# Attention in steps of two key tiles, with context and softmax sums on column groups of the array

**Profile.** One profiled execution on the slowest core, in us unless ns is written; L12 is line 12 of the kernel. 1 busy time (PEld: TensorE's weight loads), 2 busy tenths in 40 slices (PEclk: granted clock), 3 DMA queues, 4 the chain that ended last, 5 costly groups with the idle time before them and its releaser, 6 DMA issues.

```text
span 3424.0 us, 49187 instructions; the slowest of 8 cores (3396.6 to 3424.0 us)
## 1 busy us (share of the span) xinstructions
PE 3289.1 (96%) x16548; PEld 1497.3 (44%) x16548; DVE 1631.6 (48%) x2072; ACT 1089.1 (32%) x1893; POOL 241.0 (7%) x279
## 2 busy tenths in 40 slices
PE   4799999999999998999999999999999999999999
PEld 2444444444444442444444444444444444444444
DVE  5455556565665654223555555455555544541111
ACT  2367677677777777200000000000000000000000
POOL 1011111111111110000000000000000001110000
PEclk9899999999999999999999999999999999999999
DMA  7465545454645563223544444434444447775453
GB/s 192 109 144 129 131 135 147 125 145 127 168 136 128 147 173 102 81 63 128 178 168 166 168 166 170 158 114 138 141 133 131 140 131 220 222 229 150 147 153 118
DMA packets 236211, 500.87 MB, mean 146 GB/s; under 512 B 112320, under 2 KB 130368, under 8 KB 214976
## 3 DMA queue, kind: packets, MB, share of 16 engines
q1 hardware_dynamic: 103584, 374.50, 33.2%
q0 software_dynamic: 25488, 58.21, 9.2%
q10 hardware_dynamic: 106896, 65.03, 7.3%
HBM read 459.90 MB, written 56.10 MB: 151 GB/s over the span
## 4 chain that ended last, share of the span: by engine, by line
PE 89%; DMA 4%; DVE 3%; issue 2%; ACT 1%; SPq 1%; DVEq 0%; ACTq 0%
PE px L808 35%; PE po L828 17%; PE ring L703 12%; PE ring L723 7%; PE psc L772 6%; PE ring L708 5%; PE sc L753 5%; DMA qs<-qe 2%; DMA xs<-x 1%; DMA gch<-w 1%; ACT expb L607 1%; SPq L379 1%; PE po L839 1%; PE ring L711 1%; DVE gacc L1034 1%
## 5 line engine op out<-in xcount | busy, mean ns | idle before, releaser
L808 PE MATMUL px<-XNT,wb 128*128 128x512 bf16 x5632 | 1216.0, 379 | 1.2 <-DVE small L1071 1.2
L808 PEld LDWEIGHTS px<-XNT,wb 128*128 128x128 bf16 x5632 | 551.0, 98 | 665.7 <-issue 1.7
L607 ACT ACTIVATE expb<-sc,small 128x512 bf16<-128x512 f32 (+3 forms) x1280 | 719.5, 626 | 325.0 <-PE sc L753 292.1
L703 PE MATMUL ring<-XNT,Wqk 128*128 128x512 bf16 x2048 | 523.9, 387 | 3.8 <-DVE small L884 2.5
L633 ACT ACTIVATE sgb<-px 128x512 f32<-128x512 f32 x176 | 105.3, 598 | 1290.1 <-PE px L808 1290.1
L1057 DVE TENSOR_TENSOR hidb<-sgb,px 128x512 bf16<-128x512 f32 x176 | 121.1, 688 | 574.0 <-PE px L808 573.9
L772 PE MATMUL psc<-expb,V 128*128 128x512 bf16 (+3 forms) x1280 | 348.5, 353 | 19.4 <-DVE expb L1000 12.7
L828 PE MATMUL po<-w3a,hch 128*128 128x512 bf16 x1408 | 305.7, 380 | 3.8 <-DVE w3a L969 3.8
L828 PE MATMUL po<-w3b,hch 128*128 128x512 bf16 x1320 | 285.1, 379 | 0.0
L708 PE MATMUL ring<-Wv,XNT 128*128 128x256 bf16 x2048 | 269.3, 277 | 8.3 <-DVE small L884 8.3
L703 PEld LDWEIGHTS ring<-XNT,Wqk 128*128 128x128 bf16 x2048 | 170.3, 99 | 237.8 <-issue 88.2
(11 more groups left out here) (75 smaller groups left out, 1799.3 us busy)
## 6 DMA issues: line engine op xcount, KB each, us to landing
gch<-w SPq DMA_DIRECT2D x176, 512.0 KB, 4.6
stg<-w SPq DMA_DIRECT2D x88, 1024.0 KB, 7.1
g<-w SPq DMA_DIRECT2D x44, 1024.0 KB, 5.2
hch<-hid_sc SPq DMA_DIRECT2D x64, 704.0 KB, 5.3
hid_sc<-hidb ACTq DMA_DIRECT2D x176, 128.0 KB, 3.3
w3s<-w SPq DMA_DIRECT2D x88, 256.0 KB, 3.1
w3s<-w POOLq DMA_DIRECT2D x88, 256.0 KB, 6.4
xs<-x SPq DMA_DIRECT2D x16, 1024.0 KB, 8.6
```

Source lines behind the costliest of these rows:

```text
L607: e.activation(expb[t % 3][:, h * 512:h * 512 + 512 - off], sc[t % 2][:, h * 512:h * 512 + 512 - off], AF.Exp, bias=negm[p % 2][:, h:h + 1 ...
L703: ins = e.matmul(ps[:, :], Wqk[a % 2][:, c:c + 128], XNT[:, (b * DT + m) * 512:(b * DT + m) * 512 + 512], start=first, stop=last)
L808: ins = e.matmul(pp[u % 4][:, :], wb[i % 4][:, dt * 128:(dt + 1) * 128], XNT[:, (lb * DT + dt) * 512:(lb * DT + dt) * 512 + 512], start=(d ...
```

**Timings so far.**

| | before |
|---|---|
| time, median of 3 runs | 3426.45 us |
| the profiled execution's own time | 3425.99 us |
| its span, slowest core | 3424.0 us (cores from 3396.6) |
| TensorE busy | 3289.1 us, 96% of the span |
| VectorE busy | 1631.6 us, 48% |
| ScalarE busy | 1089.1 us, 32% |
| GpSimd busy | 241.0 us, 7% |
| TensorE, context products (line 772) | 348.5 us, 1280 of them |
| TensorE, score products (line 753) | 231.5 us, 1280 of them |
| ScalarE, exponentials (line 607) | 719.5 us, 1280 of them |

**Computes.**

```python
xn = layernorm(x)                         # x: 8 x 2048 x 2048
q, k, v = rope(xn @ wq.T + bq), rope(xn @ wk.T + bk), xn @ wv.T + bv   # 32 heads of 64
attn = softmax(where(causal, q @ k.T / 8, -inf))
s = (attn @ v) @ wo.T + bo
g = silu((sigmoid(xn @ Q(w1).T) * (xn @ Q(w2).T)) @ Q(w3).T)           # 5632 hidden
out = x + s * g
# Q(w) = clip(round(w / (mean(|w|) + 1e-8)), -1, 1)
```

**Patch.** A step now takes two key tiles (20 steps in a pair, 320 in all). The scores of a head for both tiles lie side by side in one PSUM tensor, and one exponential covers them. The two heads' context products have 64 stationary columns each and write the two partition halves of one bank. The sums are products of their own with 32 columns of ones, four for each key tile: two heads by two halves of 256 queries, each on 32 partitions of a second bank. One copy takes context and sums to SBUF. Ln and Exp run on 128 x 256 sums in place, and eight DMAs for each block spread the reciprocals to the partitions and queries of the context, which one multiply then scales. Scores are issued one step (two tiles) ahead, and there are two buffers of exponentials; copied sums and reciprocals have two buffers each. V loses its columns of ones. The fill is placed in the same order over the 20 steps.

```diff
-    expb = [AT(f"expb{i}", [128, 1024], BF16, O_EXP + 2048 * i) for i in range(3)]
-    cs = AT("cs", [128, 1024], F32, O_CS)
-    rr = AT("rr", [128, 512], F32, O_R)
+    expb = [AT("expb0", [128, 2048], BF16, O_EXP), AT("expb1", [128, 2048], BF16, O_V1 + 16384)]
+    cs = [AT(f"cs{i}", [128, 768], F32, O_EXP + 4096 + 3072 * i) for i in range(2)]
+    rr = [AT("rr0", [128, 512], F32, O_R), AT("rr1", [128, 512], F32, O_V1 + 20480)]
...
-    STEPS = [(p, qb, kt) for p in range(NPR) for qb in range(QB) for kt in range(4 * qb + 4)]
+    STEPS = [(p, qb, kp) for p in range(NPR) for qb in range(QB) for kp in range(2 * qb + 2)]
...
+    def keys(t):
+        qb, kp = STEPS[t][1], STEPS[t][2]
+        offs = [max(0, 2 * kp + j - 4 * qb) * 128 for j in range(2)]
+        second = 256 if kp == 2 * qb + 1 else 512
+        return [(2 * kp, offs[0], 0), (2 * kp + 1, offs[1], second)], second + 512 - offs[1]
...
+        def spread(b):
+            e.wait_ge(a_r, 2 * (b + 1))
+            if b >= 2:
+                e.wait_ge(v_cx, b - 1)
+            for h in range(2):
+                for half in range(2):
+                    g = 2 * h + half
+                    for i in range(2):
+                        e.dma_start(out=rr[b % 2][h * 64 + i * 32:h * 64 + i * 32 + 32, half * 256:half * 256 + 256],
+                                    in_=cs[b % 2][g * 32:g * 32 + 32, 512:768]).then_inc(d_rr[b % 2], 16)
...
-            e.activation(rr[0:64, :], cs[64:128, 0:512], AF.Ln, scale=2.0 ** 52).then_inc(a_r, 1)
-            e.activation(rr[64:128, :], cs[0:64, 512:1024], AF.Ln, scale=2.0 ** 52).then_inc(a_r, 1)
-            e.wait_ge(a_r, 3 * b + 2)
-            e.activation(rr[:, :], rr[:, :], AF.Exp, bias=rsc[:, :], scale=-1.0).then_inc(a_r, 1)
+            e.wait_ge(v_cs, b + 1)
+            s = cs[b % 2][:, 512:768]
+            e.activation(s, s, AF.Ln, scale=2.0 ** 52).then_inc(a_r, 1)
+            e.wait_ge(a_r, 2 * b + 1)
+            e.activation(s, s, AF.Exp, bias=rsc[:, :], scale=-1.0).then_inc(a_r, 1)
...
                 for h in range(2):
                     e.wait_ge(p_sc, 2 * t + h + 1)
-                    if t >= 3:
-                        e.wait_ge(p_av, 2 * (t - 3) + h + 1)
-                    e.activation(expb[t % 3][:, h * 512:h * 512 + 512 - off],
-                                 sc[t % 2][:, h * 512:h * 512 + 512 - off], AF.Exp,
+                    if t >= 2:
+                        e.wait_ge(p_av, t - 1)
+                    e.activation(expb[t % 2][:, h * 1024:h * 1024 + w], sc[h][:, 0:w], AF.Exp,
                                  bias=negm[p % 2][:, h:h + 1], scale=0.125).then_inc(a_ex, 1)
...
         def scores(t):
-            if t >= 2:
-                e.wait_ge(a_ex, 2 * (t - 1))
-            for h in range(2):
-                e.matmul(sc[t % 2][:, h * 512:h * 512 + 512 - off],
-                         kT[p % 2][h * 64:h * 64 + 64, kt * 128:kt * 128 + 128],
-                         qT[p % 2][h * 64:h * 64 + 64, qb * 512 + off:qb * 512 + 512],
-                         start=True, stop=True).then_inc(p_sc, 1)
+            if t >= 1:
+                e.wait_ge(a_ex, 2 * t)
+            for j, (kt, off, at) in enumerate(keys(t)[0]):
+                for h in range(2):
+                    ins = e.matmul(sc[h][:, at:at + 512 - off],
+                                   kT[p % 2][h * 64:h * 64 + 64, kt * 128:kt * 128 + 128],
+                                   qT[p % 2][h * 64:h * 64 + 64, qb * 512 + off:qb * 512 + 512],
+                                   start=True, stop=True)
+                    if j == 1:
+                        ins.then_inc(p_sc, 1)
...
         def context(t):
-            for h in range(2):
-                if kt == 0 and p + qb > 0:
-                    e.wait_ge(v_cs, 2 * (p * QB + qb) - 1 + h)
-                c = (kt * 2 + pl) * 192 + h * 64
-                e.matmul(psc[:, h * 512 + off:h * 512 + 512], V[g % 2][:, c:c + 128],
-                         expb[t % 3][:, h * 512:h * 512 + 512 - off],
-                         start=(kt == 0), stop=(kt == 4 * qb + 3)).then_inc(p_av, 1)
+            if kp == 0 and b >= 1:
+                e.wait_ge(v_cs, b)
+            for (kt, off, at) in keys(t)[0]:
+                for h in range(2):
+                    c = (kt * 2 + pl) * 128 + h * 64
+                    e.matmul(psc[h * 64:h * 64 + 64, off:512], V[g % 2][:, c:c + 64],
+                             expb[t % 2][:, h * 1024 + at:h * 1024 + at + 512 - off],
+                             start=(kt == 0), stop=(kt == 4 * qb + 3))
+            for (kt, off, at) in keys(t)[0]:
+                for h in range(2):
+                    for half in range(2):
+                        c0, c1 = max(off, half * 256), half * 256 + 256
+                        if c0 < c1:
+                            r, s = (2 * h + half) * 32, 512 - half * 256
+                            ins = e.matmul(psc[r:r + 32, s + c0:s + c1], ones_b,
+                                           expb[t % 2][:, h * 1024 + at + c0 - off:h * 1024 + at + c1 - off],
+                                           start=(kt == 0), stop=(kt == 4 * qb + 1 + 2 * half))
+            ins.then_inc(p_av, 1)
...
-        scores(0)
-        scores(1)
         for t in range(NT):
-            if t + 2 < NT:
-                scores(t + 2)
+            if t + 1 < NT:
+                scores(t + 1)
             for (item, m0, m1) in CHUNK[t]:
                 run_item(item, m0, m1)
             context(t)
...
-            e.tensor_tensor(ctxo[qb][0:64, :], cs[0:64, 0:512], rr[0:64, :], ALU.mult).then_inc(v_cx, 1)
-            e.tensor_tensor(ctxo[qb][64:128, :], cs[64:128, 512:1024], rr[64:128, :], ALU.mult).then_inc(v_cx, 1)
+            e.tensor_tensor(ctxo[qb][:, :], cs[b % 2][:, 0:512], rr[b % 2][:, :], ALU.mult).then_inc(v_cx, 1)
...
+            if t - 1 in BLK_END:
+                b = BLK_END[t - 1]
+                e.wait_ge(p_av, t)
+                if b >= 2:
+                    e.wait_ge(v_cx, b - 1)
+                e.tensor_copy(cs[b % 2][:, :], psc[:, 0:768]).then_inc(v_cs, 1)
```

More of the change, by code:

```diff
@@ L70, in build_nc @@
     X_SZ = DT * L * 2
-    V_SZ = 2 * LT * 192 * 2
-    O_XNT = (TOP - (X_SZ + 4 * V_SZ + 94208)) // 64 * 64
+    V_SZ = 2 * LT * 128 * 2
+    O_XNT = (TOP - (X_SZ + 143360)) // 64 * 64
     O_V0 = O_XNT + X_SZ
-    O_V1 = O_V0 + 2 * V_SZ
-    O_WQK = O_V1 + 2 * V_SZ
+    O_V1 = O_V0 + 24576
+    O_WQK = O_V1 + 24576
     O_WV = O_WQK + 16384
@@ L92, in AT @@
         return nc.alloc_sbuf_tensor_at(n, sh, dt, offset=off)
-    cst = SB("cst", [128, 320], BF16)
+    cst = SB("cst", [128, 352], BF16)
     ones_f = SB("ones_f", [128, 128], F32)
@@ L106, in build_nc @@
     st6 = [small[:, 48:72], small[:, 72:96]]
[L107 removed]
+    tri, ident, bones, ones_b = cst[:, 0:128], cst[:, 128:256], cst[:, 256:320], cst[:, 320:352]
     XNT = AT("XNT", [128, DT * L], BF16, O_XNT)
[L112 removed]
+    V = [AT("V0", [128, 2 * LT * 128], BF16, O_V1), AT("V1", [128, 2 * LT * 128], BF16, O_V1 + V_SZ)]
     xs = [AT("xs0", [128, D], F32, O_V0), AT("xs1", [128, D], F32, O_V0 + 8192),
@@ L178, in build_nc @@
     d_ctx = [SEM(f"d_ctx_st{i}") for i in range(QB)]
+    d_rr = [SEM("d_recip0"), SEM("d_recip1")]
     d_wo = [SEM("d_wo0"), SEM("d_wo1")]
@@ L189, in build_nc @@
     d_xob, d_sob, d_out = SEM("d_xob"), SEM("d_sob"), SEM("d_out")
-    v_ms, g_ms = SEM("v_memsets"), SEM("g_memsets")
+    v_ms = SEM("v_memsets")
     v_st, a_sd, v_rs, v_xc = SEM("v_stats"), SEM("a_std"), SEM("v_rstd"), SEM("v_centred")
@@ L213, in build_nc @@
     MK = [0]
-    for (p, qb, kt) in STEPS:
-        MK.append(MK[-1] + (1 if kt >= 4 * qb else 0))
-    BLK_END = {t: p * QB + qb for t, (p, qb, kt) in enumerate(STEPS) if kt == 4 * qb + 3}
+    for (p, qb, kp) in STEPS:
+        MK.append(MK[-1] + (1 if kp >= 2 * qb else 0))
+    BLK_END = {t: p * QB + qb for t, (p, qb, kp) in enumerate(STEPS) if kp == 2 * qb + 1}
+    LAST = {b: t for t, b in BLK_END.items()}
+    def keys(t):
[3 more added lines that the diff above has]
+        return [(2 * kp, offs[0], 0), (2 * kp + 1, offs[1], second)], second + 512 - offs[1]
     NMM = {"q": DT, "k": DT, "v": 2 * DT, "o": DT, "n": 2, "m": 1, "g": 1}
@@ L287, in build_nc @@
         if g < NSG:
-            inside[(("v", g, vt + 2), 6)] = ("n", P, 2)
-            inside[(("v", g, vt + 2), 18)] = ("n", P, 3)
+            inside[(("v", g, vt + 1), 6)] = ("n", P, 2)
+            inside[(("v", g, vt + 1), 18)] = ("n", P, 3)
             inside[(("v", g, vt + 3), 4)] = ("m", P, 0)
-            fill(p * SPP, qk + [("v", g, vt + j) for j in range(VT // 2)], inside, SPP - p % 2)
+            fill(p * SPP, qk + [("v", g, vt + j) for j in range(VT // 2)], inside, SPP)
         else:
-            fill(p * SPP, qk, inside, 27)
-            for b, t in ((2, 32), (3, 33)):
+            fill(p * SPP, qk, inside, 13)
+            for b, t in ((2, 15), (3, 16)):
                 short = new_item("n", P, b)
@@ L297, in build_nc @@
```

(112 more changed lines are left out.)

20 lines of the change are left out of this document (4 added, 16 removed).

**After the run.** Slower: a run takes 1.0% more time than it did.

The change made the kernel 1.0% slower: the ratio to the kernel before is 1.0102, with a 95% interval of 1.0079 to 1.0125. The forecast was 3372 us, in a range of 3300 to 3450; the profiled execution took 3460.74 us against 3425.99 us before. (The ratio compares undisturbed runs; the median of all four runs of after, 3817.26 us, has runs in it in which one die ran at a lower clock, and is not used.)

The account below looks back on a forecast made before the run. TensorE was taken to bound the attention. Two key tiles falling from 1.70 to about 1.48 us save about 3.5 us a head pair, 55 us over 16 pairs, giving 3372 us, between 3300 and 3450.

Parts of the forecast that it names:

- The step's price: Attention products and changeovers of a full step of two key tiles: about 1.48 us against 1.70, saving 0.22.
- the rival that I named: Full steps: eight sum products run serially or expose weight loads, 0.65 us more each, about 3520 us; no separate chance given.
- The sum over a pair: Attention, 12 full and 8 diagonal steps per head pair: about 3.5 us saved a pair, 55 us in all.
- So the sum is TensorE's: Attention stretch, 700 to 850 us: TensorE, busy 146.82 of 150 us, is the bound, so its work sets the time.
- The one wait that I did go through: Scores wait for all exponentials of the step before: 2.5 us or less against some 3.1 of fill and context, mostly hidden.
- the chance of 0.44 within 2%: Whole kernel: 0.44 for a time within 2%, beside 0.38 for faster and 0.18 for slower by over 2%.

**Why the prediction was wrong.**

**The main cause.** The change does save TensorE work, 3.2 us in each head pair and some 50 us in all 16, and loses more than that to new waits of TensorE for VectorE and to the lower clock behind them. Eight DMAs for each block of queries, which carry the reciprocals of the softmax sums to the partitions of the context, hold back the DMAs that VectorE waits for; and two short products a pair now follow too closely on the use of their PSUM bank that VectorE has to clear. With these DMAs left out (the context is then scaled by the wrong reciprocals, so this is a measurement and not a finished kernel) and the two products moved, the kernel took 0.9811 of the time before, about 3361 us, where the change as made took 1.0102, about 3461. The two causes together cost 100 us, twice the saving.

**The step's price was right.** I read a full step of two key tiles as 1.48 us of attention products and changeovers against 1.70, a saving of 0.22. In the trace after, such a step takes 3.71 us with its fill (the projections that run between scores and context) against 2 x 1.95 = 3.90 before, a saving of 0.19. Two 64-column context products run together, and eight 32-column sum products of 256 columns pass in 0.33 us, so the rival that I named, sums one after another at 3520 us, did not come about. The Trainium skill, TensorEngine Tiling (Array Packing), "Available Configurations", lists four tiles of 32 columns, and "Key Properties" says that tiles work in parallel and that a change of mode drains the engine. The trace agrees: the sums run side by side, and each change of shape adds about 0.1 us, as a drain would.

**The sum over a pair was close.** I put the saving at 3.5 us a pair. With the waits removed, TensorE is busy for 71.1 us in an undisturbed pair, against 74.3 before (the mean of two pairs in a row at full clock): 3.2 us. Twelve full steps at 0.19 give 2.3 of it, so the eight diagonal steps gave about 0.1 us each, less than a full one, as I had said.

**The step that failed: "So the sum is TensorE's".** I took the engine's 98% busy share before as a property of the stretch and carried it over, as if the other engines, having less to do, could only be less in the way. VectorE did have less to do (491 us against 593 in pairs 1 to 13, counted from 0), and yet TensorE's idle time there went from 23 to 35 us, by core, to 60 to 72, because VectorE works through its queue in order and stood waiting in it: in one case a product waited 4.85 us for a reduction of 0.68 us that came behind six other operations. Busy share said nothing about how soon VectorE would get to the one operation that frees a bank. The one wait that I did go through, scores for the exponentials of the step before, mostly hid, as I had said: 24.6 us after against 21.4 before.

**Not priced: the DMAs that spread the reciprocals.** The prediction has no term for them. They are 512 issues from SyncE, in the queue from which the half swaps for the rope (the rotation of Q and K) and the weight chunks for VectorE's gamma reductions (sums over the feed-forward weights) are also issued. One block's eight took SyncE 4.9 to 6.7 us, and the swaps' median time from issue to landing rose from 2.4 to 3.8 us. Leaving the DMAs out gave back 75 us. Keeping them but awaiting none gave back only 16 us, so VectorE's own wait for the reciprocals is the smaller part; how the rest divides between SyncE's issue time, its waiting before it issues and the transfers stays open. In pair 14 alone VectorE once waited 14.1 us for them on the slowest core, and TensorE 11.1 us behind it (5 to 8 us on the other cores). The Trainium skill, DMA: Bandwidth & Descriptors, "Issuing engines are not separate DMA queues", says that the issue time is usually small beside the DMA. Here it was 0.59 us against 2.4 us to landing, which is small for one and is not for eight in a row ahead of a swap.

**Not seen: distances counted in steps.** The fill was kept in much the same order, with twice as much in each step. Before, two norm products that share a PSUM bank lay in different steps, and so did an item of V and the bound product that takes its bank; after, each of these two lies in one step, while VectorE comes to the first one's result in its next step. The waits were 33.6 us for the norm product and 32.8 us for the bound product; before, all waits of the two for VectorE came to 9.0 and 3.5. Sharing a step was not enough by itself: the third and fourth norm products of a pair share a bank and a step as well, and the wait between them came to 0.4 us in all. In the trace read, VectorE stood idle there and reduced the third at once, while ahead of its reduction of the first stood a rope, a gamma reduction, two masks of the diagonal and a scale that waited for a DMA. With the DMAs kept, moving the second norm product and the bound product (and a rope by one step) gave 50 us back. In the last pair the output projection still began with step 8, now of 20 steps instead of 40; beginning with step 5 and shortening the other distances gave another 10 us.

**What the waits cost besides.** After one such wait (3.80 us idle out of 5.70) TensorE ran at a lower clock: 7 us without a gap at a mean of 0.62. This made the loss larger than the idle time alone, and it went with the waits: in pairs 1 to 13 of core 7 the same products took 953 us of busy time at a mean clock of 0.97 with the change as made, and 929 us at 0.99 with the DMAs left out and the products moved. That is about 24 us.

**The chances.** A saving of 55 us against waits that the prediction had not gone through deserved a range that went further up than 3450 us; slower by up to 2% was covered by the chance of 0.44 within 2%, but the direction forecast was faster.

**What to carry to other kernels.**

When a software pipeline's step is made longer, every distance that is counted in steps grows with it, and whatever shared a buffer from one step to the next now shares it within one: list, for each short product on the bounding engine, who frees its bank, at which step, and what stands ahead of that in the freeing engine's queue, before and after. Price small DMAs by the queue that issues them and by what stands behind them in it, not by their bytes. A fall of busy time on an engine off the critical path is no relief if that engine works in order and waits for something that the change adds.

**What was not expected of the hardware.**

What had been in doubt: four 32-column products on separate column groups ran as well side by side as two 64-column ones: eight of them, 256 columns each, in 0.33 us from start to start, changeover included.

A DMA of 32 KB occupied SyncE's queue for about as long as one of 64 KB: the median issue was 0.59 us for the spread of 32 partitions and 0.59 us for a swap of 32 partitions, while a gamma chunk of 512 KB on 128 partitions took 0.33 us. So it was not the bytes that made the issue long; what did was not tried.
